# Self loops of graph attention taken out of the edge sweep, with one tile schedule for all sweeps

### Which function is being tuned?

```python
def gatv2_layer(x, Wl, bl, Wr, br, att, Wres, bias, src, dst):
    xl = x @ Wl.T + bl
    xr = x @ Wr.T + br
    m = jax.nn.leaky_relu(xl[src] + xr[dst], NEG_SLOPE)
    e = m @ att
    emax = jax.ops.segment_max(e, dst, num_segments=N)
    ex = jnp.exp(e - emax[dst])
    denom = jax.ops.segment_sum(ex, dst, num_segments=N)
    alpha = ex / denom[dst]
    out = jax.ops.segment_sum(alpha[:, None] * xl[src], dst, num_segments=N)
    return out + x @ Wres.T + bias

loops = jnp.arange(N)
src = jnp.concatenate([edge_index[0], loops])
dst = jnp.concatenate([edge_index[1], loops])
h = gatv2_layer(emb, ..., src, dst)
h = jax.nn.relu(h)
out = gatv2_layer(h, ..., src, dst)
```

### What was edited?

The self loop of a node leaves the edge list: its score is computed per node in a prologue of the sweep and kept in SBUF, the sweep stores the window's running maximum beside the accumulator, and the next node stage merges the two with one Exp. With that all sweeps use the schedule of 832 tiles, and schedule A is not built any more. Of a node stage's three products only xl stays there; the products for xr and for the residual (with the layer's input added in the second layer) move to the sweep's prologue, from a transposed input kept in SBUF. The weights are transposed once, while the tables are prepared.

```diff
-TILES_B = -(-(EDGES // P + WINDOWS + 1) // STEP) * STEP
-TILES_A = -(-(EDGES // P + 2 * WINDOWS + 1) // STEP) * STEP
+TILES = -(-(EDGES // P + WINDOWS + 1) // STEP) * STEP
...
 (prepare_tables)
                 for b in range(BLOCKS):
-                    for k in "AB":
-                        gather(pool, src_i[k][:, b, :], t.src_all, k, b).then_inc(s_rows, 16)
-                        gather(pool, dst_i[k][:, b, :], t.dst_all, "A" if k == "A" else "Bprev", b).then_inc(s_rows, 16)
+                    gather(pool, src_i[:, b, :], t.src_all, "edge", b).then_inc(s_rows, 16)
+                    gather(pool, dst_i[:, b, :], t.dst_all, "before", b).then_inc(s_rows, 16)
...
+def self_coefficients(dve, step, t, layer, b, acc, part, rest, s_part):
+    windows = slice(b * BATCH, (b + 1) * BATCH)
+    score = t.self_score[layer][:, windows]
+    peak = rest[:, 0, :]
+    step(dve.tensor_tensor(part[:, 0, :], acc[:, :, D + 1], t.ceiling[:, windows], ALU.min))
+    step(dve.tensor_tensor(peak, part[:, 0, :], score, ALU.max))
+    step(dve.tensor_tensor(part[:, 0, :], part[:, 0, :], peak, ALU.subtract))
+    dve.tensor_tensor(part[:, 1, :], score, peak, ALU.subtract).then_inc(s_part, 1)
+
+def self_shares(dve, step, acc, own, rest):
+    step(dve.tensor_tensor(rest[:, 1, :], acc[:, :, D], own[:, 0, :], ALU.mult))
+    step(dve.tensor_tensor(rest[:, 1, :], rest[:, 1, :], own[:, 1, :], ALU.add))
+    step(dve.reciprocal(rest[:, 0, :], rest[:, 1, :]))
+    step(dve.tensor_tensor(own[:, :, :], own[:, :, :], bcast_mid(rest[:, 0, :], 2), ALU.mult))
...
 (attention_nodes, vector: all loads are issued at the start, a buffer per batch)
-                        step(dve.reciprocal(rec[:, :], acc[:, p, :, D]))
-                        step(dve.tensor_tensor(H[:, p], acc[:, p, :, 0:D], bcast_last(rec[:, :], D), ALU.mult))
-                        step(dve.tensor_tensor(H[:, p], H[:, p], res[:, p], ALU.add))
-                        dve.tensor_scalar(H[:, p], H[:, p], 0.0, None, ALU.max).then_inc(s_h, 1)
...
-                        dve.tensor_tensor(O[:, p, w, :], prod[:, n % 4, 0:3 * P], biases[:, :, :].rearrange("p k c -> p (k c)"),
-                                          ALU.add).then_inc(s_o, 1)
+                    for w in range(BATCH):
+                        last = dve.scalar_tensor_tensor(out=H[:, b % 2, w, :], in0=own_row[:, b, w, :], scalar=own[:, b % 2, 1, w:w + 1],
+                                                        in1=res[:, b, w, :], op0=ALU.mult, op1=ALU.add)
+                    step(last)
+                    for w in range(BATCH):
+                        last = dve.scalar_tensor_tensor(out=H[:, b % 2, w, :], in0=acc[:, b, w, 0:D], scalar=own[:, b % 2, 0, w:w + 1],
+                                                        in1=H[:, b % 2, w, :], op0=ALU.mult, op1=ALU.add)
+                    last.then_inc(s_h, 1)
...
 (attention_sweep, tensor: the prologue)
+                def right_b(b):
+                    wait(pe, s_right_taken, b - 1)
+                    for w in range(BATCH):
+                        last = pe.matmul(banks[:, 2 * (b % 2) + w // 4, (w % 4) * P:(w % 4 + 1) * P], t.hT[:, b * BATCH + w, :],
+                                         t.att_wt[layer][:, 1, :], start=True, stop=True)
+                    last.then_inc(s_right, 1)
+                def both_b(b):
+                    wait(pe, s_own_taken, b - 1)
+                    for c in range(2):
+                        out, windows = half(4 + 2 * (b % 2), c)
+                        last = pe.matmul(out, t.att_wsum[layer][:, :],
+                                         t.hT[:, b * BATCH + windows.start:b * BATCH + windows.stop, :].rearrange("p w n -> p (w n)"),
+                                         start=True, stop=True)
+                    last.then_inc(s_both, 1)
+                def skip_b(b):
+                    wait(pe, s_skip_taken, b - 1)
+                    pe.wait_ge(s_right_taken, NBATCH)
+                    for w in range(BATCH):
+                        last = pe.matmul(banks[:, 2 * (b % 2) + w // 4, (w % 4) * P:(w % 4 + 1) * P], t.hT[:, b * BATCH + w, :],
+                                         t.att_wt[layer][:, 2, :], start=True, stop=True)
+                    last.then_inc(s_skip, 1)
+                def own_b(b):
+                    pe.wait_ge(s_own_leaky, b + 1)
+                    for w in range(BATCH):
+                        last = pe.matmul(banks[:, 5 + 2 * (b % 2), 3 * P + w:3 * P + w + 1], own_leaky[:, b % 2, w, :],
+                                         t.att_cols[layer][:, 2:3], start=True, stop=True)
+                    last.then_inc(s_own, 1)
+                for b in range(NBATCH):
+                    right_b(b)
+                run_batches([(0, both_b), (0, skip_b), (1, own_b)])
                 pe.wait_ge(s_init, 2)
+                pe.wait_ge(s_skip_taken, NBATCH)
+                pe.wait_ge(s_own_taken, NBATCH)
...
 (attention_sweep, scalar: the window's maximum into the stored accumulator)
+                def peak_g(g, q, r):
+                    wait(act, s_max, g + 1)
+                    wait(act, s_stored[q % 4], 16 * uses(q, r, 4))
+                    act.activation(acc[:, q % 4, :, C], run_max[:, bass.ds(g * GROUP + 1, GROUP)], ACT.Copy).then_inc(s_peak, 1)
...
-                run_groups(act, groups, [(2, outside_t), (1, relu_g), (4, weight_g), (3, exps_g), (7, store)])
+                run_groups(act, groups, [(2, outside_t), (1, relu_g), (4, weight_g), (3, exps_g), (6, peak_g), (7, store)])
...
 (max_nodes, vector; the sum of x and res on GpSimd goes, and ScalarE does an Exp per batch)
-                    step(dve.reciprocal(rec[:, :], acc[:, i, :, D]))
+                    self_coefficients(dve, step, t, 1, b, acc[:, i], part, rest, s_part)
+                    dve.wait_ge(s_own, b + 1)
+                    self_shares(dve, step, acc[:, i], own, rest)
...
-                    step(dve.tensor_tensor(y[:, p], acc[:, i, :, 0:D], bcast_last(rec[:, :], D), ALU.mult))
-                    dve.wait_ge(s_base, b + 1)
-                    dve.tensor_tensor(y[:, p], y[:, p], x[:, i], ALU.add).then_inc(s_used, 1)
+                    for w in range(BATCH):
+                        last = dve.scalar_tensor_tensor(out=y[:, p, w, :], in0=own_row[:, i, w, :], scalar=own[:, 1, w:w + 1],
+                                                        in1=res[:, i, w, :], op0=ALU.mult, op1=ALU.add)
+                    step(last)
+                    for w in range(BATCH):
+                        last = dve.scalar_tensor_tensor(out=y[:, p, w, :], in0=acc[:, i, w, 0:D], scalar=own[:, 0, w:w + 1],
+                                                        in1=y[:, p, w, :], op0=ALU.mult, op1=ALU.add)
+                    last.then_inc(s_used, 1)
```

More of the change, by code:

```diff
@@ L146, in allocate @@
     t.ones = sb("ones", [P, P])
[L147 to L150, removed]
+    t.window = sb("window", [P, BLOCKS])
+    t.start = sb("start", [P, BLOCKS])
+    t.offsets = {n: sb(f"offsets_{n}", [P, BLOCKS], I32) for n in ("edge", "before", "ew", "ea4", "ea8")}
+    t.last_tile = sb("last_tile", [P, WINDOWS], I32)
     t.filled = sb("filled", [P, WINDOWS])
-    t.window_row = {x: sb(f"window_row_{x}", [1, TABLE], I32) for x in "AB"}
-    t.same = {x: sb(f"same_{x}", [P, TABLE]) for x in "AB"}
+    t.ceiling = sb("ceiling", [P, WINDOWS])
+    t.window_row = sb("window_row", [1, TABLE], I32)
+    t.same = sb("same", [P, TABLE])
     t.newwin = sb("newwin", [P, TABLE])
-    t.src = {x: sb(f"src_{x}", [P, TABLE], I32) for x in "AB"}
-    t.dstrel = {x: sb(f"dstrel_{x}", [P, TABLE]) for x in "AB"}
+    t.src = sb("src", [P, TABLE], I32)
+    t.dstrel = sb("dstrel", [P, TABLE])
     t.lastrel = sb("lastrel", [P, TABLE])
     t.dinv_sb = sb("dinv_sb", [P, WINDOWS])
+    t.att_wt = [sb(f"att_wt{i}", [P, 3, P]) for i in range(2)]
+    t.att_wsum = [sb(f"att_wsum{i}", [P, P]) for i in range(2)]
+    t.att_bias = [sb(f"att_bias{i}", [P, 3, P]) for i in range(2)]
+    t.att_cols = [sb(f"att_cols{i}", [P, 3]) for i in range(2)]
+    t.att_bsum = [sb(f"att_bsum{i}", [P, 1]) for i in range(2)]
+    t.hT = sb("hT", [P, WINDOWS, P])
+    t.self_score = [sb(f"self_score{i}", [P, WINDOWS]) for i in range(2)]
     t.ea4 = sb("ea4", [P, TABLE, 4])
@@ L318, in _ @@
                 step(dve.tensor_scalar(t.filled[:, :], tiles[:, :], 1.0, None, ALU.min))
[L320 to L324, removed]
+                step(dve.tensor_scalar(t.ceiling[:, :], t.filled[:, :], 2 * BIG, -BIG, ALU.mult, ALU.add))
@@ L328, in _ @@
[L328 to L352, removed]
@@ new lines, in _ @@
+                step(dve.tensor_scalar(last_f[:, :], tile0[:, 1:], -1.0, 0.0, ALU.add, ALU.max))
+                step(dve.tensor_copy(t.last_tile[:, :], last_f[:, :]))
+                for b in range(BLOCKS):
+                    tile = tile_f[:, b:b + 1]
+                    step(dve.tensor_scalar(junk[:, 0:WINDOWS - 1], tile0[:, 1:WINDOWS], tile, 0.0, ALU.is_le, ALU.add,
```

(194 more changed lines are left out.)

316 lines of the change are left out of this document (156 added, 160 removed).

### What does the profiler show before the change?

The page is one execution under the profiler, slowest core; times in us unless marked ns, Lnnn a source line. Parts: engine busy times, 40 slices in busy tenths (PEclk is TensorE's granted clock), DMA queues, the critical chain, the costliest instruction groups (busy, mean ns, idle before and its releaser), DMA issues. The chain is left out here.

```text
span 6674.3 us, 137677 instructions
## 1 busy us (share of the span) xinstructions
PE 4697.7 (70%) x28161; PEld 3766.7 (56%) x28161; DVE 4454.2 (67%) x15880; ACT 2605.2 (39%) x6951; POOL 4242.7 (64%) x4387
## 2 busy tenths in 40 slices
PE   0588888866888888468899974799999844444432
PEld 0367777754777777346777763566666533333332
DVE  5477777745777777578889975577777654444446
ACT  0155555532555555212222212688888620000000
POOL 2277777733777777247777750577777527777772
PEclk9799999988999999779999987899999865555555
DMA  3588888877898888779999992455555644444454
GB/s 100 158 209 208 208 209 208 209 125 184 210 208 208 209 209 208 116 197 254 258 260 263 269 209 78 121 153 154 152 152 155 131 132 106 106 105 105 106 100 74
DMA packets 1430376, 1138.87 MB, mean 171 GB/s; under 512 B 182230, under 2 KB 1248408, under 8 KB 1430023
## 3 DMA queue, kind: packets, MB, share of 16 engines
q1 hardware_dynamic: 836391, 544.23, 31.3%
q0 software_dynamic: 139904, 289.53, 22.8%
q10 hardware_dynamic: 453936, 303.63, 16.8%
HBM read 746.87 MB, written 399.10 MB: 172 GB/s over the span
## 5 line engine op out<-in xcount | busy, mean ns | idle before, releaser
L497 POOL DMA_INDIRECT as_rows<-xl,src_A x1792 | 1711.1, 955 | 818.8 <-issue 542.6
L776 PE MATMUL as_z<-ident,as_rows 128*128 128x128 f32 x3584 | 744.2, 290 | 445.8 <-DMA as_rows<-xl,src_A 380.9
L497 POOL DMA_INDIRECT ms_rows<-ha,src_B x832 | 799.7, 961 | 290.3 <-issue 250.1
L497 POOL DMA_INDIRECT es_rows<-sv,src_B x832 | 817.9, 983 | 253.6 <-issue 253.0
L497 POOL DMA_INDIRECT ns_rows<-xd,src_B x832 | 788.7, 948 | 284.5 <-issue 253.4
L1899 PE MATMUL ns_total<-ns_rows,ns_pick 128*128 128x129 f32 x1664 | 430.0, 439 | 659.9 <-DMA ns_rows<-xd,src_B 652.4
L776 PEld LDWEIGHTS as_z<-ident,as_rows 128*128 128x128 f32 x3584 | 560.1, 197 | 515.5 <-issue 428.8
L1899 PEld LDWEIGHTS ns_total<-ns_rows,ns_pick 128*128 128x128 f32 x1664 | 372.6, 329 | 717.2 <-DVE ns_pick L1911 437.5
L777 PE MATMUL as_z<-as_hot_t,as_xr 128*128 128x128 f32 x3584 | 712.9, 282 | 0.0
L814 DVE SCALAR_TENSOR_TENSOR as_leaky<-as_z,as_leaky 128x512 f32<-128x512 f32 x448 | 309.8, 692 | 550.8 <-ACT as_leaky L743 516.9
L743 ACT ACTIVATE as_leaky<-as_z 128x512 f32<-128x512 f32 x448 | 267.6, 597 | 1005.0 <-PE as_z L777 976.1
(11 more groups left out here) (342 smaller groups left out, 10704.1 us busy)
## 6 DMA issues: line engine op xcount, KB each, us to landing
slab_att<-as_acc ACTq DMA_DIRECT2D x448, 258.0 KB
as_xr<-xr SPq DMA_DIRECT2D x1792, 64.0 KB
as_dst_row<-dst_rows_A SPq DMA_DIRECT2D x448, 256.0 KB
slab_equi<-es_acc SPq DMA_DIRECT2D x208, 512.0 KB
slab_max<-ms_acc ACTq DMA_DIRECT2D x208, 258.0 KB
slab_norm<-ns_acc SPq DMA_DIRECT2D x208, 258.0 KB, 3.3
ms_dst_row<-dst_rows_B ACTq DMA_DIRECT2D x208, 256.0 KB
ms_seg_row<-seg_rows ACTq DMA_DIRECT2D x208, 256.0 KB
```

What stands on the lines that cost most here:

```text
L497: pool.indirect_dma_start(out=rows[:, q, j, 0:width], out_offset=None, in_=table, in_offset=bass.IndirectOffsetOnAxis(ap=t.src[sched][:, n ...
L776: pe.matmul(out, rows[:, q, j, 0:D], t.ident[:, :], start=True, stop=False, skip_group_check=True)
```

### How long did it take before?

| | before |
|---|---|
| median of three runs | 6654.31 us |
| profiled execution: time / span | 6676.14 us / 6674.3 us |
| mean granted TensorE clock | 0.858 |
| TensorE matmul busy | 4697.7 us (70%) |
| VectorE busy | 4454.2 us (67%) |
| ScalarE busy | 2605.2 us (39%) |
| GpSimd busy | 4242.7 us (64%) |
| attention gathers (L497, 1792 of them) | 1711.1 us busy, 955 ns each |
| moved by DMA | 1138.87 MB, mean 171 GB/s |

### Faster or slower?

Faster: a run takes 2.2% less time than it did.

The changed kernel takes 6509.98 us (median of four runs, 6509.56 to 6523.45) where the kernel before takes 6654.12 us (four runs, 6652.96 to 6662.04): a ratio of 0.9784 (95% interval 0.9772 to 0.9795), 144 us less.

What follows compares the result with a forecast made beforehand. The prediction took GpSimd's gather issue to pace both attention sweeps. Sweeps -120, node stage between them -38, first node stage -30, preparation -25, stage behind the second sweep +60 make -153 us: 6500 us, between 6425 and 6580.

Steps and rivals of the forecast that it cites:

- 64 tiles less in each of two sweeps: Both attention sweeps: GpSimd's issue sets the pace at 1.26 us a tile; 49 x 1.26 of about 102 us shortening per sweep.
- The padding: Behind the last edge in each attention sweep: gathering one row 128 times costs 2.7 us a tile, 15 tiles fewer.
- The prologue: Ahead of each attention sweep's first group: some 300 TensorE instructions take 65 us; the ring covers 40 us, some 42 us lost.
- The node stage between the sweeps: Between the two attention sweeps: one product instead of three, a third of the stores and all loads ahead save 38 us.
- The node stage behind the second sweep: After the second attention sweep: narrow and tiny VectorE operations and an Exp round trip add about 8 us per batch, 60 in all.
- The preparation and the first node stage: Before the first attention sweep: 25 us less from fewer gathers, transposes and half the schedule; 30 us less in the node stage.
- The strongest case against: Attention groups: ScalarE's added copy of the maximum stretches each by 0.8 us, giving back 330 us, ending at 6830 us; slower 0.05.

### Why the forecast of the total held, and which of its steps did not

**The main cause: 64 tiles less in each of two sweeps paced by GpSimd.** The forecast was that GpSimd, issuing gathers without a pause at 1.26 us a tile, sets the pace of the attention sweeps, so that each tile less is worth its issue time. That is shown: 64 empty tiles put back into each sweep (with padding that reads different rows) cost 158 us, 1.23 us a tile, and behind the prologue GpSimd went on issuing without a pause. The two sweeps won some 90 us each by this and by their shorter padding (64 x 1.23 + 15 x 0.7 is 89 us), and 57 and 50 us net, which is 107 of the 166 us between the two profiled executions; 80 us came from the preparation and the first node stage, and the node stage behind the second sweep gave 32 us back.

**The padding: right in kind, too dear.** The forecast put 2.7 us on each of 15 padding tiles less. The mechanism was right: they gather one row 128 times, and with different rows in the padding the DMA engines carry 173 to 217 GB/s there in place of 68. But the 15 tiles of difference cost about 2 us each (1.25 us of issue and 0.7 us of slow DMA), and with such rows in both kernels the change is still worth 128 us of its 144.

**The prologue: right in kind, 9 us too dear in the first sweep.** The prologue is the products for xr and for the residual and the self loops' scores, computed ahead of the first group of tiles. A loss of 42 us per sweep was expected, since 32 gathers, which fill the ring of buffers, cover only 40 us of it; GpSimd stood idle 33 us in the first sweep and 42 us in the second. With the prologue cut to the product for xr, 33.5 us of that idle time went and the span fell by 32.6 us. What was left, 20 us per sweep, is put down to the product for xr and its way through HBM: in the kernel before, which has no prologue, GpSimd did not wait there at all. No run took this product out.

**The node stage between the sweeps: this step failed.** With one product instead of three, a third of the stores and all loads issued ahead it was to be 38 us shorter; it became 3 us longer. The forecast took the stage to be bound by work, and the change cut the work, but tied the engines into a ring: VectorE makes the input of batch b and then waits for the product of batch b-1; TensorE multiplies batch b-1 only after it has transposed batch b, which waits for that input. VectorE waited 4.1 to 4.8 us in nearly every 11 us batch, 28.6 us in all. TensorE's granted clock was 0.50 to 0.64 meanwhile; 0.50 is the lower of its two levels (1.2 of 2.4 GHz), and it had been idle for 34 us when the first batch came. With the product taken two batches behind, and nothing else changed, the stage took 78.6 us instead of 105.3, which is 27 of the 41 us that were missing. Of the other 14 us the trace has 11 at the start of the stage, where the loads issued ahead had been counted as a gain: VectorE waits 23 us for slab tiles, and ScalarE issues 14 loads before the Exp that VectorE needs, so that work on the first batch begins 29 us behind the last accumulation instead of 18. No run changed this start, so what it costs is argued and not shown.

**The node stage behind the second sweep: right in kind, half the size.** 60 us more were expected, 8 us in each of seven batches; it was 32 us, 4.5 us a batch. The wait for Exp is there (3 us of each batch, 21.4 us in all), with a table load of 1283 ns for Exp and one for Sqrt. The Trainium skill, "ScalarE activation tables: per-element evaluation and per-set limits", section "What a function is on this engine", puts two functions of different sets one table load of 1283 ns apart; the trace agrees to the nanosecond. Two things were overlooked: narrow operations of 348 ns overlap, so that seven take 1.93 us; and GpSimd's addition, which the change removes, had been stretching VectorE's operations. Counted on VectorE, the narrow operations take 10 us more than the two wide ones did, the tiny ones 8 us more and the wait for Exp 21 us, and 8 us of stretched tiny operations are gone: 31 us. No run took these terms apart.

**The preparation and the first node stage: too small.** 25 us less were expected in the preparation; it was 42.5 us, of which 40 are won ahead of the first transpose of the tables (at 111.8 us instead of 152.1), where the second schedule is no longer built and gathered. The first node stage gave 37 us instead of 30. The runs did not take either apart.

The errors cancelled: 41 us lost between the sweeps and 13 us in them, against 28 us less given back behind them and 25 us more won ahead of them. That the total came out within 10 us of 6500 us is partly luck. The strongest case against, ScalarE's added copy slowing every group, did not occur: 318 gathers in 400 us, as before.

### What carries over to other kernels?

Where one engine issues without a pause and sets the pace, count its instructions: each one less is worth its issue time, and work put ahead of the loop costs what its ring of buffers can't cover. Cutting the work of a short pipelined stage can buy nothing if two engines then wait for each other within one batch; before pricing such a stage by busy time, follow one batch around and see which engine's next step needs which other engine's step of the same batch. Before issuing all loads ahead, look at what the issuing engine has to do next, as it may hold up the first batch. Padding indices should point to different rows.

### What did the runs show of the hardware that was not expected?

Gathering one row of HBM 128 times is much dearer than gathering 68 to 116 different rows. Where this was the padding, the DMA engines were 0.96 busy at 68 GB/s; with spread indices as many gathers ran at 217 GB/s and 0.84. The kernel before has 41 such tiles in each attention sweep and 26 in each of three others; with spread indices and nothing else changed it took 161.5 us less, more than the 144 us that the whole change brought.

A wide addition of GpSimd can stretch a tiny operation of VectorE over its whole length. In the node stage behind the second sweep of the kernel before, an operation on 128x7 values that usually takes 0.17 us took 2.07 us, starting with GpSimd's addition at 2824.66 us. One with a single input, which takes 0.17 us where GpSimd is idle, took 2.00 us from 2814.45 us on, beside GpSimd's addition of 2814.36 us. First GpSimd's row, then VectorE's from the same stretch:

```profile
2824.66 2.07 POOL L987 TENSOR_TENSOR mn_x<-mn_x,mn_res 128x896 f32<-128x896 f32 x1 [8.23 <-DMA mn_x<-x_pad]
```

```profile
2824.47 0.17 DVE L892 TENSOR_SCALAR mn_stats<-mn_stats 128x7 f32<-128x7 f32 x1
2824.67 2.07 DVE L893 TENSOR_TENSOR mn_stats<-mn_stats 128x7 f32<-128x7 f32 x1
```

The Trainium skill, "SBUF — State Buffer", section "SBUF: two separate sides", describes a port pair that VectorE and GpSimd hold in turns, for whole instructions, where VectorE has two SBUF inputs against a GpSimd operation that reads SBUF; the row of 2824.67 us agrees, 2.07 us on both engines.
